# Decoder, norm-sum and weight-rounding work moved within the setup steps of an adaLN and feed-forward kernel

**Profile.** One profiled execution on the slowest core, in us unless ns is written; L12 is line 12 of the kernel. 1 busy time (PEld: TensorE's weight loads), 2 busy tenths in 40 slices (PEclk: granted clock), 3 DMA queues, 4 the chain that ended last, 5 costly groups with the idle time before them and its releaser, 6 DMA issues. The chain is left out here.

```text
span 411.6 us, 6280 instructions
## 1 busy us (share of the span) xinstructions
PE 360.2 (88%) x1922; PEld 301.4 (73%) x1922; DVE 311.0 (76%) x609; ACT 280.7 (68%) x407; POOL 162.7 (40%) x182
## 2 busy tenths in 40 slices
PE   3628978899767998999899989999998999998996
PEld 2526968786645687888788878877887888687885
DVE  2683549896977798979897988898889897785452
ACT  1267359296567976897589759975996699963620
POOL 2120970007102960396049504940591069113131
PEclk9968589899659999999999999999999999999999
DMA  7990001920000000110020003000100010000011
GB/s 241 443 377 20 2 1 42 345 73 2 0 1 0 3 2 0 57 47 1 2 72 30 0 0 97 5 0 0 51 2 0 2 52 2 0 28 25 0 53 51
DMA packets 13415, 21.91 MB, mean 53 GB/s; under 512 B 1744, under 2 KB 10576, under 8 KB 12752
## 3 DMA queue, kind: packets, MB, share of 16 engines
q1 hardware_dynamic: 12816, 21.42, 14.7%
q10 hardware_dynamic: 576, 0.20, 0.3%
HBM read 17.42 MB, written 4.19 MB: 53 GB/s over the span
## 5 line engine op out<-in xcount | busy, mean ns | idle before, releaser
L1350 PE MATMUL pbank<-wst,gelu 128*128 128x258 f32 x512 | 124.0, 384 | 0.1
L1350 PEld LDWEIGHTS pbank<-wst,gelu 128*128 128x128 f32 x512 | 92.9, 190 | 12.0 <-issue 0.2
L408 POOL TENSOR_TENSOR rstd<-ln_stat,minus_half 128x1 f32<-128x1 f32 x32 | 18.0, 561 | 138.4 <-DVE ln_stat L954 138.4
L523 ACT ACTIVATE hid<-cv 128x512 f32<-128x512 f32 x64 | 71.2, 1163 | 1.4 <-DVE cv L861 0.9
L853 DVE SCALAR_TENSOR_TENSOR cv<-hbank,convw_s,cv 128x504 f32<-128x504 f32 x64 | 47.1, 739 | 18.7 <-ACT cv L516 17.9
L516 ACT ACTIVATE cv<-hbank,convb_s,convw_s 128x512 f32<-128x512 f32 x64 | 48.6, 776 | 15.6 <-PE hbank L1231 12.9
L590 ACT ACTIVATE hq<-hq_int 128x1024 bf16<-128x1024 int8 x32 | 36.1, 1128 | 26.5 <-DVE hq_int L900 26.5
L1231 PE MATMUL hbank<-xq_hi,w1q 128*128 128x512 f32 x128 | 43.8, 424 | 6.2 <-DVE cv L861 4.2
L429 POOL TENSOR_TENSOR square_sum<-square_sum,square 128x512 f32<-128x512 f32 x36 | 46.2, 1284 | 1.8
L861 DVE SCALAR_TENSOR_TENSOR cv<-hbank,convw_s,cv 128x504 f32<-128x504 f32 x64 | 46.8, 733 | 0.0
L1231 PE MATMUL hbank<-xq_lo,w1q 128*128 128x512 f32 x128 | 41.5, 406 | 0.0
(11 more groups left out here) (155 smaller groups left out, 606.6 us busy)
## 6 DMA issues: line engine op xcount, KB each, us to landing
xt_in<-in_x_t SPq DMA_DIRECT2D x8, 512.0 KB, 7.7
xs<-in_x SPq DMA_DIRECT2D x8, 512.0 KB, 8.0
xs<-in_dec_w SPq DMA_DIRECT2D x1, 3840.0 KB, 18.9
out<-xs SPq DMA_DIRECT2D x7, 512.0 KB, 3.2
hid<-in_w_t SPq DMA_DIRECT2D x2, 1024.0 KB, 10.1
gelu<-in_fc_t SPq DMA_DIRECT2D x1, 1024.0 KB, 12.1
gelu<-in_proj_t SPq DMA_DIRECT2D x1, 1024.0 KB, 19.2
modw_s<-in_mod_w SPq DMA_DIRECT2D x1, 256.0 KB, 3.1
```

Of the source, the lines that this page charges most:

```text
L523: nc.scalar.activation(hid[:, :, c], cv[:, c % 4, :], ACT.Silu).then_inc(silu_done, 1)
L1350: nc.tensor.matmul(pj[:, 0:C + 2], gelu[:, p, c, t * P:(t + 1) * P], wst[:, c, :], start=(c == 0), stop=(c == HC - 1))
```

**Old kernel.**

| | before |
|---|---|
| median of 3 runs (lowest to highest) | 412.92 us (412.04 to 414.84) |
| profiled execution, its own time | 413.72 us |
| its span in the trace | 411.6 us |
| busy: TensorE, VectorE, ScalarE, GpSimd | 360.2, 311.0, 280.7, 162.7 us |
| TensorE busy in 40 to 60 us, granted clock | 17.11 us, 0.66 |
| TensorE busy in 160 to 200 us, granted clock | 38.21 us, 1.00 |

**Computes.**

```python
def _L0_cond_ref(x, w, weight, bias, affine_w, affine_b):
    gain = 1.0 / np.sqrt(W_DIM).astype(np.float32)
    styles = w @ (affine_w * gain).T + affine_b
    ws = weight[None, :, :] * styles[:, None, :]
    dcoefs = jax.lax.rsqrt(jnp.sum(ws * ws, axis=2) + 1e-08)
    xm = x * styles[:, None, :]
    y = jnp.einsum('blc,oc->blo', xm, weight) * dcoefs[:, None, :]
    return jnp.clip(y + bias, -CLAMP, CLAMP)

# _L0_ffn_ref: bit_linear rounds activations to 8 bits (scale from the row's
# largest value) and weights to -1, 0, 1 (scale from the mean absolute weight)
    h = bit_linear(x, w1)
    h = depthwise_conv1d(h.transpose(0, 2, 1), conv_w, conv_b).transpose(0, 2, 1)
    h = jax.nn.silu(h)
    return bit_linear(h, w2)

# _L1_cond_ref
    U = (mu @ W_dec + b_dec).reshape(B, IN_DIM + 1, K)      # K = 30
    param = jnp.einsum('bik,kj->bij', U, V)
    out = jnp.einsum('bsd,bde->bse', x, param[:, :-1, :]) + param[:, -1, :][:, None, :]

# _L1_ffn_ref (absmean: weights to -1, 0, 1)
    h = jnp.einsum('btd,hd->bth', x, absmean(W_fc))
    h = layernorm(jax.nn.gelu(h, approximate=False), ln_w, ln_b)
    return jnp.einsum('bth,dh->btd', h, absmean(W_proj))

x = x + _L0_ffn_ref(_L0_cond_ref(x, cond_512, ...), ...)
x = x + _L1_ffn_ref(_L1_cond_ref(x, cond_512, ...), ...)
```

**Patch.** The decoder weights are loaded right behind w1, with a semaphore of their own, and w2, the second group's input, the convolution's weights and fc come behind them. Units 0 and 1 go on TensorE into step -1, units 2 to 5 behind the convolution of step 0, units 6 and 7 behind the transposes. All units are taken from PSUM by one ScalarE copy each; the bias is added by GpSimd, once for each half. w2 is rounded before the convolution of step 0, the scales of fc and proj are computed at other places, and `proj_sums`, `offset_product` and `norm_tables` move from step 0 into step 1. The combined weight moves behind the w2 products. The second group's modulation waits until the first group is quantised.

```diff
...

         stylew_s, declw_s, declb_s, u_last = x1[:, 0, :], x1[:, 1, 0:P], x1[:, 1, P:2 * P], x1[:, 3, 0:P]
-        v_s = x1[:, 2, :].rearrange("p (k n) -> p k n", k=CK)
         x1_t = sb("x1_t", [P, CK, GT])
         z_tok = sb("z_tok", [P, TT, P // KP, KP])
+        v_s = z_tok[:, 0:2, :, :].rearrange("p t q r -> p t (q r)")
         z_parts = sb("z_parts", [P, GT], F32R)
         gelu = sb("gelu", [P, 2, HC, GT])
...
         ld_w = {n: sem("ld_" + n) for n in raw}
         ld_conv = sem("ld_conv")
+        ld_units = sem("ld_units")
         ld_dec = sem("ld_dec")
         ld_ln = sem("ld_ln")
...
         g_step = sem("g_step")
         u_ready = sem("u_ready")
-        u_copied = sem("u_copied")
         u_taken = sem("u_taken")
+        u_biased = sem("u_biased")
         u_last_step = sem("u_last_step")
         proj_quant = sem("proj_quant")
...
             return (gbank[1], hbank[0], hbank[2], hbank[3])[t]

-        def total_bank(n):
-
-            return pbank[n % 2]
+        def total_at(n):
+
+            return (pbank[0][:, 0:1], hbank[3][:, 0:1], hbank[2][:, 0:1], pbank[1][:, GT - 1:GT])[n]


...
             sp.dma_start(xt_in[:, 0, :, :], x_t[:, :, 0:GT]).then_inc(ld_xt[0], 16)
             sp.dma_start(raw["w1"], w1_t.rearrange("p a b -> p (a b)")).then_inc(ld_w["w1"], 16)
+            sp.dma_start(decw_s, dec_w).then_inc(ld_units, 16)
             sp.dma_start(raw["w2"], w2_t.rearrange("p a b -> p (a b)")).then_inc(ld_w["w2"], 16)
+            sp.dma_start(xt_in[:, 1, :, :], x_t[:, :, GT:2 * GT]).then_inc(ld_xt[1], 16)
             sp.dma_start(convw_s[:, :, :], conv_w).then_inc(ld_conv, 16)
             sp.dma_start(convb_s[:, :], conv_b).then_inc(ld_conv, 16)
-            sp.dma_start(xt_in[:, 1, :, :], x_t[:, :, GT:2 * GT]).then_inc(ld_xt[1], 16)
             sp.dma_start(raw["fc"], fc_t.rearrange("p a b -> p (a b)")).then_inc(ld_w["fc"], 16)
-            sp.dma_start(decw_s, dec_w).then_inc(ld_dec, 16)
             sp.dma_start(decb_s[:, :, :], dec_b).then_inc(ld_dec, 16)
             sp.dma_start(declw_s, dec_last_w).then_inc(ld_dec, 16)
...
                 pool.wait_ge(setup_dve, 3)
                 wait_past(pool, y_psum, 2 * n)
+                if isinstance(n, int) and n == 1:
+                    pool.wait_ge(xq_ready, TT)
                 for k in range(CK):
                     nc.gpsimd.tensor_tensor(
...
                                             ALU.mult, ALU.add).then_inc(proj_quant, 1)

+            def decoder_bias(k):
+
+                pool.wait_ge(ld_dec, 48)
+                pool.wait_ge(u_taken, 4 * k + 4)
+                nc.gpsimd.tensor_tensor(u_all[:, k, :, 0:RANK], u_all[:, k, :, 0:RANK],
+                                        decb_s[:, k, :].unsqueeze(1).broadcast_to([P, BATCHES, RANK]), ALU.add)\
+                  .then_inc(u_biased, 1)
+
             def centred_proj():
-

                 pool.wait_ge(l1_tables, 2)
...
                 if isinstance(j, int) and s == 0:
                     ternary_raw(2, "fc", fc_quant)
-                    scaled_proj()
                 if a2 is not None:
                     modulate(a2)
+                if isinstance(j, int) and s == 0:
+                    scaled_proj()
+                    decoder_bias(0)
+                    decoder_bias(1)
                 if isinstance(j, int) and s == 1:
                     centred_proj()
...
                 r *= 8
                 act.wait_ge(u_ready, unit + 1)
-                for q in range(min(8, RANK - r)):
-                    take = nc.scalar.activation(u_all[:, k, :, r + q],
-                                                unit_bank(unit)[:, q * BATCHES:(q + 1) * BATCHES], ACT.Identity,
-                                                bias=decb_s[:, k, r + q:r + q + 1])
-                take.then_inc(u_taken, 1)
+                m = min(8, RANK - r)
+                nc.scalar.activation(u_all[:, k, :, r:r + m],
+                                     unit_bank(unit)[:, 0:m * BATCHES].rearrange("p (r b) -> p b r", r=m),
+                                     ACT.Copy).then_inc(u_taken, 1)

             def centre_tap(n, c):
...
                 _, a, b, d, e = stages(j, s)
                 setup = s if isinstance(j, int) else None
-                if setup == 0:
-                    round_weight(1, "w2")
                 if b is not None:
                     for c in range(2, 4):
                         centre_tap(num(b), c)
-                    load_table(ACT.Silu)
-                if setup == 0:
-                    weight_sum(3, "proj")
+                    if setup != 0:
+                        load_table(ACT.Silu)
                 if a is not None:
                     take_demod(a, 0)
...
                         silu(num(b), c)
                 if setup == 0:
-                    for unit in range(4, UNITS):
+                    weight_sum(3, "proj")
+                    for unit in range(2, 6):
                         take_unit(unit)
                 if setup == -1:
...
                     weight_sum(1, "w2")
                     weight_sum(2, "fc")
+                    take_unit(0)
+                    take_unit(1)
                 if d is not None and setup != FINAL:
                     take_x1t(d)
...
                 if a is not None:
                     high_xq(a)
+                if setup == -1:
+                    round_weight(1, "w2")
+                if setup == 0:
+                    for unit in range(6, UNITS):
+                        take_unit(unit)
                 if d is not None:
                     for c in range(HC):
...

             weight_sum(0, "w1")
+            load_table(ACT.Silu)
             schedule(act, step)

...
                 done = 4 * n
                 dve.wait_ge(wtotal_ready, n + 1)
-                nc.vector.tensor_scalar(wstat[:, n, 0:1], total_bank(n)[:, 0:1], 1.0 / WN, None, ALU.mult)\
+                nc.vector.tensor_scalar(wstat[:, n, 0:1], total_at(n), 1.0 / WN, None, ALU.mult)\
                   .then_inc(wscale_step, 1)
                 dve.wait_ge(wscale_step, done + 1)
...
                   .then_inc(done, 1)

-            def decoder_unit(unit):
-
-                k, r = divmod(unit, KP // 8)
-                r *= 8
-                m = min(8, RANK - r)
-                dve.wait_ge(ld_dec, 64)
-                dve.wait_ge(u_ready, unit + 1)
-                nc.vector.tensor_tensor(
-                    u_all[:, k, :, r:r + m].rearrange("p b r -> p r b"),
-                    unit_bank(unit)[:, 0:m * BATCHES].rearrange("p (r b) -> p r b", r=m),
-                    decb_s[:, k, r:r + m].unsqueeze(2).broadcast_to([P, m, BATCHES]),
-                    ALU.add).then_inc(u_copied, 1)
-
             def decoder_last():

                 dve.wait_ge(u_ready, UNITS + 1)
+                dve.wait_ge(ld_dec, 48)
                 nc.vector.tensor_tensor(u_last, pbank[0][:, 0:P], declb_s, ALU.add).then_inc(u_last_step, 1)
                 dve.wait_ge(u_last_step, 1)
...
                     if b is not None:
                         conv(b, [c])
-                    if setup == 0 and c == 0:
-                        weight_scale(2)
-                    if setup == 0 and c == 3:
-                        weight_scale(3)
-                    if setup == 0 and c >= 4:
-                        decoder_unit(c - 4)
                     if c in (1, 3) and a is not None:
                         demodulate(a, c // 2)
...
                     clip(a)
                     quantise(a)
-                if setup == 1:
-                    combined_weight()
                 if setup == -1:
                     ternary(0, w1q[:, :, :], w1_quant)
+                    weight_scale(1)
                 if setup == GROUPS:
                     add_squares(e, range(5, HC))
...
                 if b is not None:
                     hidden_max(b, 0)
+                if setup == 0:
+                    weight_scale(3)
+                if setup == 1:
+                    combined_weight()
                 if b is not None and d is not None and setup != FINAL:
                     split_z(d)
...
                     low_part(a, 1)
                 if setup == -1:
-                    weight_scale(1)
+                    weight_scale(2)
                     ternary(1, w2q[:, :, :], w2_quant)
                 if e is not None:
...
                 elif b is not None:
                     hidden_quantise(b, range(2, TT))
-                    if setup == 0:
+                    if setup == 1:
                         norm_tables()
                 if b is None and e is not None:
...
                 pe.wait_ge(wsum_ready, n + 1)
                 pe.wait_ge(consts_ready, 7)
-                if n == 2:
-                    pe.wait_ge(wscale_step, 1)
+                if n in (1, 2):
+                    pe.wait_ge(y_scaled, 2)
                 if n == 3:
-                    pe.wait_ge(wscale_step, 5)
```

(66 more changed lines are left out.)

**After the run.** Change in run time: -1.6%.

The changed kernel takes 406.79 us (median of 4 runs, 405.82 to 407.47) against 413.18 us for the kernel before (median of 4 runs, 412.04 to 414.84): a ratio of 0.9841, 95% interval 0.9801 to 0.9881. It is faster by 6.4 us; the forecast was 402 us, and its range of 396.5 to 409 us holds the time. The profiled span is 405.2 us against 411.6.

What follows compares the result with a forecast made beforehand. It took VectorE's in-order convolution as the path of the first setup step, and TensorE as nearly always busy from about 125 us. Sum: 412.9 - 11 (first step) + 0 (second) = 402 us, between 396.5 and 409.

Steps and rivals of the forecast that it cites:

- Start: First setup step: first group's hidden products perhaps 1.5 us later, at about 32 us; convolution starts at about 35.
- The convolution's end: VectorE, first setup step: eight chunks at about 1.5 us and two demodulations of 0.69 end it near 49.5 us.
- The second group's start: TensorE, end of first setup step: second group's hidden products 11 us earlier, near 72 us, after 1 to 6 given back.
- gains 3, pays 3: Second setup step: gains about 3 us as combined weight no longer splits hidden products, pays about 3 for norm sums.
- GpSimd has idle time for bias and centring: Second setup step: GpSimd's added bias and centring work fits its idle time; no us booked for it.
- the change leaves [the part from about 125 us] alone: From the third group's hidden products on: TensorE nearly always busy, part untouched by the change, no us booked.
- The feared other side: Setup steps: half-clock units take back 14.4 of 15 us, second step about 5 longer: 417 us; slower by over 1%: 0.04.
- units 2 to 5 at half clock: TensorE, ahead of the transposes: 4 x 3.65 us, taking back 14.4 of the 15 us gained in the convolution.

**Why the prediction was right in direction and range, and 5 us too low.**

The main cause of the faster kernel is that TensorE's decoder units no longer stand between the first group's hidden products, where VectorE's convolution waited for them. The convolution took 15.76 us instead of 27.18, a wait of 8.51 us in it fell to 0.77, and four bias additions of about 1 us each left VectorE's list. Two runs show the units' part from either side. With the kernel before as it was but four of its units cut from eight products to one (5.28 us of TensorE instead of 10.58), that wait fell to 2.96 us, the step became 6.45 us shorter and the kernel ran at 0.985 of its time. That is nearly as much as the whole change gained, since nothing was given back later. With the changed kernel's units 2 and 3 put back between those products, the wait was 3.87 us, the step 2.4 us longer, and the ratio to the kernel before rose from 0.984 to 0.991. The whole first step became 16.3 us shorter: 4.4 us by the earlier start of the convolution, counted from the first hidden products, 11.4 in the convolution, 0.4 behind it. What the bias additions alone were worth was not run.

- **Start.** The forecast had the first group's hidden products 1.5 us later, at about 32 us, and the convolution's start at about 35. They came at 31.86 and 35.33 us: right. ScalarE waited 2.12 us for the fc weights, which now load behind the decoder's. Rounding w2 earlier is a real but smaller part: with that alone undone the first setup step was 2.2 us longer, while the ratio, 0.9895 (0.9838 to 0.9952), cannot be told from the changed kernel's.
- **The convolution's end** was put near 49.5 us; it was 51.09. Its own terms, eight chunks of 1.5 us and two of 0.69 from 35 us on, add up to 48.4. A chunk without waits took 1.3 us; waits for ScalarE's centre taps and TensorE's modulated products, 0.3 to 1.0 us each and 3.6 in sum, had been left out.
- **The second group's start** was put near 72 us, with 1 to 6 us given back to units 2 to 5 standing ahead of the transposes. It was 67.53 us. This term was oversized: they ran at full clock, 6.97 us in all, mostly beside the last of the convolution and VectorE's clipping, and from VectorE's clipping to the second group's hidden products it took 16.44 us against 16.88 before. Two terms were not booked at all. The norm sums, 5.30 and 3.62 us, left this stretch, and units 6 and 7 came into it with 6.08 us, at half clock.
- **The second step, "gains 3, pays 3".** The step became 4.35 us longer, and the term that failed is the price of the norm sums. With them put back into the first step, the second took 38.51 us, 3.9 less than before, so the gain was sized about right. With them in it, it took 46.75: they cost 8.2 us, not 3. The first of them stood in the chain with 5.11 us. TensorE had idled 4.42 us, the products behind that ran at a granted clock of 0.50 for 2.6 us, and the sum itself at 0.68. With seven eighths of it left out the step was 3.1 us shorter.
- **"GpSimd has idle time for bias and centring" and "the change leaves [the part from about 125 us] alone".** This step was wrong too; the part behind the third group's start became 4.3 us longer. GpSimd had 33.80 us of idle time, but before the tables existed; behind them, its centring of 4.24 us pushed the squares, the next modulation and the kept tiles into the time in which VectorE rounds the next group. There a `tensor_scalar` of 128x4 took 0.87 us instead of 0.70 and the next one 0.75 instead of 0.17, and three of 128x256 took 2.36 us instead of 0.88; the stage took 9.30 us instead of 5.68. TensorE then waited 2.88 us instead of 1.28, its clock fell to half, and three groups of products took 3.0 us more (1.09, 2.06 and 3.59 instead of 0.63, 1.18 and 1.91 us). About 2.3 us of this were made good, since VectorE was already rounding the second group's hidden values while TensorE did the second norm sum. With the centring cut to one column in 256, the stage took 6.16 us and the clock stayed full in the profiled execution, and the ratio fell to 0.975, a gain of 3.7 us over the changed kernel. The Trainium skill, "SBUF — State Buffer", section "Who interferes with whom", says that VectorE's `tensor_scalar` in its two-port mode and GpSimd contend for one shared port pair, whoever issues first holding it for a whole instruction. By that rule, the trace agrees: the `tensor_reduce` between them, which the page says never contends on this chip, took 1.22 us before, after and with the centring cut. That the shared ports are the reason is argued from this; the runs show that GpSimd's timing is.
- **The norm sums a step later** neither helped nor hurt. With them back in the old step the first setup step was 12.3 us longer, the second 8.2 and the rest 4.2 us shorter, in sum 0.15 us less; the time was 408.57 us, a ratio of 0.9875 whose interval (0.9817 to 0.9933) holds that of the changed kernel. At the old place TensorE waits 5.42 us for GpSimd's scaled proj, which the change had made about 12 us later than in the kernel before.

The forecast took 11 us off for the second group's start, which came 15.1 us earlier, and nothing for what follows, which lost 4.35 and 4.3 us. These errors of 4.1 and 8.7 us partly cancel, so that the time fell within the range is in part luck. The feared other side, with the second step longer by about 5 us, came true in that half; the other half of it, units 2 to 5 at half clock, did not happen.

**What to carry to other kernels.**

Work that fills an idle engine costs what its neighbours wait for: inside a tight exchange between TensorE and VectorE 3.3 us of small products made the step 2.4 us longer, while behind it 7 us of the same products ran mostly beside work of VectorE that took its time anyway. When a late table frees an otherwise idle engine, follow what comes next in that engine's list one step further than the change itself, and lay it beside the operations of the engine it shares ports with. Judge the place of a block of work by undoing it alone: here one part, worth 12 us in its own step, changed the whole by nothing that could be measured.

**What the runs showed of the hardware.**

- A wait of 2.88 us of TensorE, with 1.09 and 0.47 us idle shortly before, was followed by products at half clock for about 6 us (0.51 granted from 147.47 to 153.60 us); with 1.74 us at the same place, in the profiled execution with the centring cut, the clock stayed at full. A small delay on VectorE was nearly doubled in this way (3.6 us became 6.6). The windows of the changed kernel show it. Each row has the stretch, its length, the busy times of TensorE's products and weight loads, VectorE, ScalarE and GpSimd, then the granted clock and two figures of the DMA:

```profile
134.00:147.50 13.50, 8.91 (x56) 7.18 (x56) 13.20 (x22) 6.53 (x10) 9.15 (x11) 0.97 0.01 1
147.50:155.50 8.00, 8.00 (x28) 6.61 (x29) 3.67 (x6) 3.48 (x7) 0.55 (x1) 0.63 0.00 0
```

- The start is not steady. In six kernels with the same order of loads the first group's hidden products began between 31.86 and 34.80 us, and ScalarE's sum over w1, which in most of them waits for its load, between 10.70 and 13.28 us. That is one execution of each. The spread of 2.9 us is 0.7 per cent of the time, so a difference of that size between two executions can come from the start alone; the distances between marks are free of it. Whether the new order of the loads makes this spread larger stays open; the two kernels with the old order, the one before and the one with short units, began at 30.66 and 30.06 us.
